# Decoder layer: the first query stack built in place, setup products moved between its score tiles, later stack transfers spread over two units

**Profiler page.** The page is one execution under the profiler, slowest core; times in us unless marked ns, Lnnn a source line. Parts: engine busy times, 40 slices in busy tenths (PEclk is TensorE's granted clock), DMA queues, the critical chain, the costliest instruction groups (busy, mean ns, idle before and its releaser), DMA issues.

```text
span 542.0 us, 10800 instructions
## 1 busy us (share of the span) xinstructions
PE 476.2 (88%) x3758; PEld 361.0 (67%) x3758; DVE 347.1 (64%) x802; ACT 221.7 (41%) x420; POOL 263.6 (49%) x369
## 2 busy tenths in 40 slices
PE   5769995998989988999999986897686899999994
PEld 5346563665756666666766654776575899999864
DVE  6455473775667757477773537786955776677764
ACT  1504352553445524455562214545234344444350
POOL 8300561665457636477573614673275740172064
PEclk9955796999999999799996897898877999999998
DMA  8480083000920029001101480000011232243122
GB/s 312 147 174 1 2 164 72 2 2 3 182 53 3 3 48 189 2 4 31 55 3 39 132 347 22 1 1 1 0 41 58 90 108 69 70 123 95 40 82 75
DMA packets 34273, 38.57 MB, mean 71 GB/s; under 512 B 4428, under 2 KB 25708, under 8 KB 33708
## 3 DMA queue, kind: packets, MB, share of 16 engines
q1 hardware_dynamic: 31884, 30.66, 22.4%
q0 software_dynamic: 2336, 7.21, 3.8%
HBM read 14.57 MB, written 10.44 MB: 46 GB/s over the span
## 4 chain that ended last, share of the span: by engine, by line
PE 65%; DVE 12%; DMA 6%; SPq 5%; POOL 5%; issue 4%; ACT 2%; DVEq 0%; POOLq 0%
PE ps L1218 9%; PE ps L1197 8%; PE ps L1233 7%; PE ps L1406 7%; PE ps L1395 7%; SPq L329 4%; PE ps L1199 3%; DMA big<-mT 3%; PE ps L1164 3%; PE ps L1174 3%; PE ps L1151 3%; POOL probT L538 2%; PE ps L1169 2%; PE ps L1126 2%; PE ps L1344 2%
## 5 line engine op out<-in xcount | busy, mean ns | idle before, releaser
L771 DVE TENSOR_REDUCE negm<-ps 128x1 f32<-128x384 f32 (+3 forms) x176 | 106.3, 638 | 66.9 <-PE ps L1199 66.0
L625 ACT ACTIVATE probT<-ps 128x1024 f32<-128x1024 f32 (+3 forms) x128 | 87.9, 699 | 96.0 <-PE ps L1218 96.0
L491 POOL TENSOR_SCALAR_AFFINE_SELECT probT<-probT 128x256 f32<-128x256 f32 x128 | 53.5, 419 | 141.9 <-ACT probT L625 141.8
L1197 PE MATMUL ps<-lstack,big 96*128 96x128 f32 (+3 forms) x256 | 85.0, 407 | 6.4 <-DMA big<-qlo 6.4
L1218 PE MATMUL ps<-big,lstack 98*128 98x512 f32 (+3 forms) x256 | 79.0, 402 | 11.4 <-DMA big<-mT 10.6
L1218 PEld LDWEIGHTS ps<-big,lstack 98*128 98x128 f32 x256 | 44.3, 204 | 40.8 <-issue 24.3
L1197 PEld LDWEIGHTS ps<-lstack,big 96*128 96x128 f32 x256 | 56.4, 223 | 8.8 <-DMA big<-qlo 4.0
L538 POOL DMA_INDIRECT probT<-y_slots,posi x32 | 30.7, 960 | 64.9 <-DMA y_slots<-ystage 55.7
L1199 PE MATMUL ps<-mask_qk,identb 128*128 128x128 bf16 x256 | 61.9, 248 | 0.0
L477 POOL TENSOR_TENSOR early<-probT 128x768 f32<-128x768 f32 x32 | 58.2, 1819 | 0.0
L1395 PE MATMUL ps<-xslotT,f_upE 128*128 128x128 f32 x368 | 49.1, 277 | 2.4 <-DVE f_upE L1039 2.0
(11 more groups left out here) (163 smaller groups left out, 801.2 us busy)
## 6 DMA issues: line engine op xcount, KB each, us to landing
big<-qhi SPq DMA_DIRECT2D x24, 256.0 KB, 5.2
big<-qlo SPq DMA_DIRECT2D x12, 256.0 KB, 7.1
x_slots<-probT POOLq DMA_DIRECT2D x2, 1472.0 KB, 9.4
xg<-x_slots SPq DMA_DIRECT2D x46, 64.0 KB
y_slots<-ystage SPq DMA_DIRECT2D x46, 64.0 KB, 1.5
f_up<-in_wup SPq DMA_DIRECT2D x1, 2304.0 KB, 8.9
f_dn<-in_wdown SPq DMA_DIRECT2D x1, 2304.0 KB, 14.4
big<-qhi SPq DMA_DIRECT2D x8, 192.0 KB, 4.1
```

What stands on the lines that cost most here:

```text
L491: nc.gpsimd.affine_select(out=probT[:, n % PIECES, :, 0:P], in_=probT[:, n % PIECES, :, 0:P], compare_op=ALU.is_ge, fill=0.0, base=0, patt ...
L625: nc.scalar.activation(probT[:, n % PIECES, :, 0:w], ps[:, 2 + 2 * (n % 2):4 + 2 * (n % 2), 0:w], ACT.Exp).then_inc(s["probs_ready"], 1)
L771: nc.vector.tensor_reduce(neg_max[:, u % 2, j, heads[0]:heads[0] + nh], ps[:, score_bank(nn), 0:nh * w].rearrange("p (h n) -> p h n", h=nh ...
L1197: nc.tensor.matmul(ps[:, score_bank(nn), m * w:(m + 1) * w], qstack[b % 2][0:R3, h, j * P:(j + 1) * P], lstack[0:R3, b * L:b * L + w], sta ...
```

**Old kernel.**

| what | value |
|---|---|
| time, median of 3 runs (lowest to highest) | 538.58 us (537.21 to 544.58) |
| span of the profiled execution | 542.0 us |
| PE busy | 476.2 us (88%) |
| DVE busy | 347.1 us (64%) |
| ACT busy | 221.7 us (41%) |
| POOL busy | 263.6 us (49%) |
| chain that ended last | PE 65%, DVE 12%, DMA 6%, SPq 5%, POOL 5% |
| DMAs `big<-qhi` and `big<-qlo`, 256 KB each | 24 and 12, median 5.2 and 7.1 us to landing |
| granted TensorE clock at 20 to 30, 30 to 60, 60 to 100 us | 0.84, 0.50, 0.86 |
| PE busy at 80 to 90 us | 3.74 of 10 us |
| PE busy at 150 to 155 and 215 to 220 us | 2.85 and 2.85 of 5 us |

**Reference program.**

```python
# self-attention: 16 heads of 64, keys and values from a latent of 32; causal
h = layernorm(x)
q = einsum('bld,dhk->blhk', h, Wq)
latent = einsum('bld,dc->blc', h, Wkv_down)
k = einsum('blc,chk->blhk', latent, Wk_up)
v = einsum('blc,chk->blhk', latent, Wv_up)
p = softmax(where(causal, einsum('bqhd,bkhd->bhqk', q, k) / sqrt(64), finfo.min))
x = x + einsum('bqhd,hdo->bqo', einsum('bhqk,bkhd->bqhd', p, v), Wout)
# cross-attention: 8 heads of 64 over 77 context vectors of width 96
x = x + xattn(layernorm(x), ctx_768)
# router to the best 2 of 8 experts (sigmoid), hidden 512, squared relu, and one shared expert
x = x + ffn(layernorm(x))
```

**Modification.** The stack of the first unit is written directly: weights with the 32 columns of a head three times over (`w_q0`) give a product of 96 rows, which ScalarE copies into `qstack`, and VectorE subtracts to leave the low part in the last 32 rows. The other three query products of batch 0, the latent product and the transposes of batches 1 to 3 come between the 11 score tiles of unit 0, and the 12 later normalisations go from VectorE to GpSimd. The score tiles no longer run 8 ahead before unit 0; unit 0 now has 19 of them in its slots instead of 11. Of the other three groups' twelve DMAs in batch 0, GpSimd issues four. For the later batches SyncE issues four of the twelve DMAs after the first unit, and the other eight a unit later, after the maxima of the third unit. The two products that fold the weights alternate instead of following each other.

```diff
-        FIRST_USES = [("latT", 0)] + [("q", (0, g)) for g in range(G)] + [("lat", 0)]
+        FIRST_USES = [("latT", 0)] + [("q0", i) for i in range(HG)]
+        BETWEEN = {2: ("q", (0, 1)), 4: ("q", (0, 2)), 6: ("q", (0, 3)), 7: ("lat", 0)}
+        BETWEEN.update({8 + b - 1: ("xT", b) for b in range(1, B)})
...
+        PER_FIRST = [0, 2, 3, 3, 3, 2, 3, 3]
...
-            lo = NS * (u + 1) + LEAD + sum(PER[:t])
-            return [divmod(n, NS) for n in range(lo, min(lo + PER[t], NS * NU))]
+            per = PER if u else PER_FIRST
+            lo = (NS * (u + 1) + LEAD if u else NS) + sum(per[:t])
+            return [divmod(n, NS) for n in range(lo, min(lo + per[t], NS * NU))]
...
+        def stack_part(b, row, part, i):
+
+            lo = 0 if b else 1
+            q = qstack[b % 2]
+            dst = q[row:row + LD, :, :].rearrange("p (g i) t -> p g i t", i=HG)[:, lo:G, i, :]
+            return dst.bitcast(F32), part[i * LD:(i + 1) * LD, lo:G, :].bitcast(F32)
...
+            def stack_high(b, row):
+
+                sp.wait_ge(s["qhi_ready"], G * (b + 1) - 1)
+                for i in range(HG):
+                    dst, src = stack_part(b, row, qhi, i)
+                    sp.dma_start(dst, src).then_inc(s[f"qstack{b % 2}"], 16)
+
+            def stack_low(b):
+
+                sp.wait_ge(s["misc_free"], MISC[("q", (b, G - 1))] + 1)
+                for i in range(HG):
+                    dst, src = stack_part(b, 2 * LD, qlo, i)
+                    sp.dma_start(dst, src).then_inc(s[f"qstack{b % 2}"], 16)
...
-            stack(0)
+            stack_high(0, 0)
+            stack_low(0)
             mrows(0)
             for u in range(NU - 1):
                 b, g = divmod(u, G)
                 mrows(u + 1)
                 if g == 0 and b + 1 < B:
-                    stack(b + 1)
+                    if b >= 1:
+                        sp.wait_ge(s["scoresT_ready"], ITEMS * G * b)
+                    stack_high(b + 1, 0)
+                if g == 1 and b + 1 < B:
+                    stack_high(b + 1, LD)
+                    stack_low(b + 1)
...
+            for t in range(2 * TB, NT):
+                first_norm(t)
+            pool.wait_ge(s["qhi_ready"], G - 1)
+            for i in range(HG):
+                dst, src = stack_part(0, LD, qhi, i)
+                pool.dma_start(dst, src).then_inc(s["qstack_mid"], 16)
...
-            for k in setup[:setup1]:
+            for k in setup[:2]:
+                evacuate(k)
+            act.wait_ge(s["setup_free"], 2)
+            for r in range(3):
+                nc.scalar.activation(w_q0[:, :, r * LD:(r + 1) * LD], wA[:, 0:P].rearrange("p (h c) -> p h c", c=LD), ACT.Copy
+                                     ).then_inc(s["first_qw_ready"], 1)
+            for k in setup[2:setup1]:
                 evacuate(k)
...
+                elif kind == "q0":
+                    act.wait_ge(s["misc_full"], i + 1)
+                    nc.scalar.activation(qstack[0][0:R3, a, :], pb[0:R3, :], ACT.Copy).then_inc(s["first_qhi_ready"], 1)
...
+                elif kind == "q0":
+                    dve.wait_ge(s["first_qhi_ready"], a + 1)
+                    low = qstack[0][2 * LD:R3, a, :]
+                    nc.vector.tensor_tensor(low, pb[2 * LD:R3, :], low.bitcast(F32), ALU.subtract
+                                            ).then_inc(s["misc_free"], 1)
...
-            for n in range(NS + LEAD):
-                maxes(*divmod(n, NS))
-                if n == NS - 1:
-                    split_max(0)
+            for k in range(NS):
+                maxes(0, k)
+                if k in BETWEEN:
+                    misc(BETWEEN[k])
+            split_max(0)
...
+            def build_A():
+
+                pe.wait_ge(s["wA_in"], 32)
+                for i in range(H // 2):
+                    for a in range(2):
+                        r = a * HD
+                        last = nc.tensor.matmul(ps[:, SETUP_BANK[a], i * LD:(i + 1) * LD], w_qT[r:r + HD, i, :],
+                                                w_kT[r:r + HD, i, :], start=True, stop=True)
+                        if i == H // 2 - 1:
+                            last.then_inc(s["setup_full"], 1)
...
-            for n in range(NS + LEAD):
-                scores(*divmod(n, NS))
-                if n == NS + 1:
-                    misc(("m", 0))
+            for use in FIRST_USES[:BEFORE]:
+                misc(use)
+            pe.wait_ge(s["consts"], 3)
+            for k in range(NS):
+                scores(0, k)
+                if k in BETWEEN:
+                    misc(BETWEEN[k])
+            for k in setup[setup1:]:
+                build(k)
+            misc(("m", 0))
```

More of the change, by code:

```diff
@@ L81, in decoder_layer @@
         w_out = early_part(2 * L, H // 2, D)
+        w_q0 = early_part(4 * L, HG, R3)
         w_kv3 = sb("w_kv3", [P, R3])
@@ L139, in decoder_layer @@
         for names in (
-                "x0_in x_in wA_in wkv_in wB_in cross_w_in router_w_in ffn_w_in qstack_first qstack0 qstack1 max_rows0 max_rows1 slot_x_in0 slot_x_in1 slot_x_in2 slot_x_in3",
+                "x0_in x_in wA_in wkv_in wB_in cross_w_in router_w_in ffn_w_in qstack_mid qstack0 qstack1 max_rows0 max_rows1 slot_x_in0 slot_x_in1 slot_x_in2 slot_x_in3",
                 "values_out0 values_out1 values_out2 values_out3 values_back slot_y_out0 slot_y_out1 slot_y_out2 slot_y_out3 y_out",
                 "pool_order consts slots_zeroed scattered0 scattered1",
-                "var_ready std_ready xn_ready x2_rstd_ready x2n_ready x3n_ready",
+                "var_ready std_ready first_rstd_ready xn_ready x2_rstd_ready x2n_ready x3n_ready",
                 "setup_full setup_free csetup_full csetup_free latent_w_ready",
@@ L157, in decoder_layer @@
                 "outputs_ready outputs_drained",
-                "misc_full misc_free qhi_ready latT_hi_ready",
+                "misc_full misc_free qhi_ready first_qw_ready first_qhi_ready latT_hi_ready",
                 "x2nT_full x2nT_free cross_scores_ready cross_shifted cross_exp_ready cross_rsum_ready",
@@ L182, in decoder_layer @@
         PER = [1, 0, 2, 2, 0, 2, 2, 2]
+        PER_FIRST = [0, 2, 3, 3, 3, 2, 3, 3]
         LEAD = 8
         def score_bank(n):
-            return n % 6 if n < NS + LEAD else n % 2
+            return n % 4 if n < NS else n % 2
         def score_tiles(u, t):
-            lo = NS * (u + 1) + LEAD + sum(PER[:t])
-            return [divmod(n, NS) for n in range(lo, min(lo + PER[t], NS * NU))]
+            per = PER if u else PER_FIRST
+            lo = (NS * (u + 1) + LEAD if u else NS) + sum(per[:t])
+            return [divmod(n, NS) for n in range(lo, min(lo + per[t], NS * NU))]
         ITEMS = 8
@@ L205, in slot_misc @@
                 uses.append(("den", u - 1))
-            if t == MAXES_AT and u + 1 < NU:
+            if t == (MAXES_AT if u else MAXES_AT + 1) and u + 1 < NU:
                 uses.append(("m", u + 1))
@@ L217, in slot_misc @@
             return uses
-        FIRST_USES = [("latT", 0)] + [("q", (0, g)) for g in range(G)] + [("lat", 0)]
+        FIRST_USES = [("latT", 0)] + [("q0", i) for i in range(HG)]
+        BETWEEN = {2: ("q", (0, 1)), 4: ("q", (0, 2)), 6: ("q", (0, 3)), 7: ("lat", 0)}
+        BETWEEN.update({8 + b - 1: ("xT", b) for b in range(1, B)})
+        BEFORE = len(FIRST_USES)
+        FIRST_USES += [BETWEEN[k] for k in sorted(BETWEEN)]
         LAST_USES = [("den", NU - 1), ("spread", NU - 1), ("out", B - 1)]
@@ L278, in decoder_layer @@
         setup1 = len(setup)
-        setup += [("xT", i) for i in range(1, B)] + [("B", 0), ("B", 1)]
+        setup += [("B", 0), ("B", 1)]
         SETUP = {k: i for i, k in enumerate(setup)}
@@ L292, in slot_csetup @@
             return csetup[m * n // slots:(m + 1) * n // slots] if m >= 0 else []
-        SETUP_BANKS = 6
+        SETUP_BANK = [0, 1, 2, 4, 5]
         ROOTS = [(0, TB), (TB, NT), (0, NT - TB), (NT - TB, NT), (0, HT), (HT, NT)]
+        STACKED = [16 * HG * n for n in (2, 3, 5, 6)]
+        def stack_part(b, row, part, i):
[3 more added lines that the diff above has]
+            return dst.bitcast(F32), part[i * LD:(i + 1) * LD, lo:G, :].bitcast(F32)
         @block.sync
@@ L412, in chain, with first_norm @@
                 pool.wait_ge(s["pool_order"], chained[0])
+            def first_norm(t):
+                nc.gpsimd.tensor_scalar(xn[:, t, :], xs[:, t, :], mv[:, t, 0:1], rstd[:, t:t + 1], ALU.subtract, ALU.mult
+                                        ).then_inc(s["xn_ready"], 1)
             chain(nc.gpsimd.memset(lstack[R3:RM, :].bitcast(F32), 1.0))
@@ L430, in _ @@
                                     pattern=[[-1, P]], channel_multiplier=1).then_inc(s["consts"], 1)
+            pool.wait_ge(s["first_rstd_ready"], 1)
+            for t in range(TB, 2 * TB):
+                first_norm(t)
             pool.wait_ge(s["consts"], 3)
@@ L555, in evacuate @@
                 act.wait_ge(s["setup_full"], i + 1)
```

(83 more changed lines are left out.)

**After the run.** Run time went up by 2.8%.

| what | before | after |
|---|---|---|
| time, median of 4 runs (lowest to highest) | 537.89 us (537.12 to 544.58) | 552.76 us (548.76 to 556.27) |
| ratio, with its 95% interval | | 1.0285 (1.0233 to 1.0337) |
| span of the profiled execution | 542.0 us | 554.5 us |
| PE busy | 476.2 us (88%) | 472.8 us (85%) |
| DVE, ACT, POOL busy | 347.1, 221.7, 263.6 us | 345.5, 224.5, 276.2 us |

A forecast was written before the change was run, and what follows sets the result against it. The prediction took TensorE to bound the self-attention, broken by waits for DMAs filling the query stack or its maxima. Start 4 us gained, later stacks zero: 538.6 less 4 is about 534.5 us, range 526 to 541.

The forecast's parts named there:

- Three such waits cost about what the three removed ones cost; I put this part at zero: Later batches' stacks: about 4 us wait per stack replaces the waits for maxima, 10.6 us in all; zero, within 3 us.
- The forecast for batch 2: Batch 2's stack: eight DMAs issued after 149 us land at about 161; first score tile, due at 156.7, waits about 4.
- the unlikely case: Later stacks: each new stack wait exceeds 4 us, then a half-clock stretch costing some 3 us; 543 us in all.
- I put it at 4 us gained: The start: transposed scores begin at about 42 us, 5.5 earlier, but eight tiles move into unit 0; net 4 us gained.
- the removed idle of 3.8 us: The start: TensorE idle of 3.8 us that the change removes, counted as what is left of the gain.
- a new idle: The start: TensorE idle before the first maxima, to be subtracted from the gain; no size given.
- the strongest way to the other side: Later stacks: three stack waits over 4 us, each followed by half clock costing some 3 us, eating the start's gain: 543 us.

**Why the prediction was wrong.**

The forecast was 534.5 us, 4 us faster; measured were 552.76 us against 537.89, slower by 2.85% (2.33 to 3.37).

**The main cause**, about 10 of the 15 us: of the twelve DMAs that fill a later batch's query stack, the change issues eight after the row maxima of the third unit, and they land too late for the next batch's first score tile. The start costs the rest, about 5.5 us. The proof of the first is in how many stand behind the maxima. With all twelve issued together ahead of the maxima, and the start of the change kept, the kernel took 543.64 us (ratio 1.0103). With eight ahead and four behind it took 528.66 us (ratio 0.9835). With four ahead and eight behind, as the change has it, it took 552.76 us (ratio 1.0285). In the last two all DMAs and all arithmetic are the same; TensorE's waits for DMAs in the later batches are 2.1 us in the one and 16.8 in the other, and the three units in which these waits fall take 40.0 us and 62.6 us.

**"Three such waits cost about what the three removed ones cost; I put this part at zero": the step that failed.** The mechanism was foreseen, its size was not: measured with the start left as it was, this term was 6.5 us (1.2%, 0.4 to 2.0) instead of zero, and with the new start about 10.
- The forecast for batch 2 had the stack land 13.5 us after the copy of the maxima, and a wait of 4 us. It landed 15.0 us after (153.18 to 168.20 us): the first of the eight was issued 2.0 us after the copy instead of 1.5, and the eight took 13.0 us from there instead of 12. Wanted 9.4 us after the copy, they made the tile wait 5.65 us; the three waits were 5.0, 5.65 and 6.1.
- Even three waits of 4.3 us are 12.9 us, 2.3 above the 10.6 they replaced. The prediction rounded that to nothing.
- The clock was left to the unlikely case. Before, two of the three removed waits were followed by a granted clock near 0.50 (those of 6.3 and of 2.2 us), and the third, of 2.15 us, by 1.00. After, all three were followed by half clock (stretches at 0.64 and 0.50 behind the waits that began at 162.5 and 231.5 us). With wait and clock together the three units take 8.0 us more; 6.2 of them are the longer waits, so most of the loss is wait, and the clock adds the smaller part.
- The Trainium skill, "TensorE: Matmul & The Clock Gate", section "What's actually happening", says that the default state is throttled and activity releases the throttle; the trace agrees for these two waits, with 0.64 and 0.50 behind them, and less so at the start, where the clock stayed at 0.50 from 44 to 64 us while TensorE was busy for 18.5 of the 20 us.

**"I put it at 4 us gained", for the start: wrong in sign.** The forecast took the removed idle of 3.8 us as the gain. With the later stacks as they were, the new start made the kernel 1.0% slower (0.66 to 1.4), 5.5 us. What the runs show of it:
- The other three groups' query products stand between the score tiles. The prediction had the last of them done at about 28 us; their stack was issued from 30.47 us, against 25.95 before, so that it lands later by about as much. With eight score tiles of the second unit ahead of the first unit again, the first of these tiles waited 8.4 us for this stack and started at 44.69 us; before the change it started at 39.68. These 5.0 us are close to the measured 5.5; that they are its cause is argued from the traces and not shown. The edit that moves the products ahead of the tiles let the first transposed scores begin at 40.48 instead of 45.24 us, but its gain in time, 0.9805 of the kernel before against 0.9835 without the edit, is within the intervals.
- The maxima wait behind this stack. TensorE stood idle for 8.51 us until 44.83 us, where 3.8 and 0.8 us of idle stood before; the prediction had named a new idle but gave it no number. The Trainium skill, "DMA: Bandwidth & Descriptors", section "Queues, rings and completion order", says that each DMA engine takes its descriptors in ring order; by that rule a small transfer waits for the large ones in front, and the trace agrees, with 5.0 us from the issue at 39.82 us to the scores that wait for it; with nothing in front of it on the queue (later stacks of eight and four, batch 2), it was 3.7 us, and no wait.
- The 3.5 us by which the first tile came earlier bought nothing. By 35.9 us before and 35.8 us after, TensorE had done the same work: the prologue's products and 11 tiles.
- Where the eight tiles stand is not the cause. With later stacks of eight and four, the kernel took 528.95 us with them ahead of the first unit again, against 528.66 with them inside it (ratios 0.9846 and 0.9835).

**What was right:** the waits for the maxima vanished in the later batches, and the strongest way to the other side was the one that came, waits for the stack with half clock behind them; but it was priced at 543 us, and slower by over 2% had a chance of 0.04.

Open: how the start's 5.5 us divide, and whether the start still costs anything once the later waits are gone. With eight and four the old start took 0.9801 of the kernel before (0.9693 to 0.9908), the new start 0.9835 (0.9784 to 0.9886), and the new start with the products ahead 0.9805 (0.972 to 0.9889); these are within the spread of the runs.

**What to carry to other kernels.**

When a group of DMAs is spread to let a small urgent one pass, count the bytes that remain behind it, and compare their landing with the first instruction that reads them. Put as much ahead as fits in the time before the urgent one is ready: here eight of twelve took the wait away, and four of twelve made a longer one. A unit that is built earlier gains nothing when the thing that ends the start is another transfer, which the earlier work now holds back.

**What the runs showed of the hardware.**

- The granted clock came back at very different times in the same program text. From 40 to 60 us the changed kernel had 0.51, and the one with later stacks of eight and four had 0.83, though both ran the same start; the first unit took 30.0 us in the one and 25.0 in the other. In the changed kernel TensorE was busy for 18.5 of the 20 us from 44 to 64 us, at 0.50 (the clock is the last but two of the columns):

```profile
44.00:64.00 20.00, 18.50 (x58) 10.94 (x59) 8.52 (x15) 7.02 (x10) 5.58 (x7) 0.50 0.00 0
```

  A single trace of such a start can be 5 us off, so times are compared by the medians.
- The change alternates two series of products that contract over 64 rows each, in the upper and the lower half of the partitions. The 32 products took 3.63 us instead of 6.20. The Trainium skill, "TensorEngine Tiling (Array Packing)", section "Theoretical Speedup", gives up to 2 times for a small dimension of 64; the trace agrees, with 1.7. Nothing came of it here, as ScalarE copied the result only at 12.70 us, behind a square root that waits for other data:

```profile
6.10 3.63 PE L1182 MATMUL ps<-w_kT,early 64*128 64x32 f32 x32 [6.10 <-DMA w_kT<-in_wkT]
...
12.58 0.21 ACT L583 ACTIVATE rstd<-rstd 128x12 f32<-128x12 f32 x1 [6.29 <-DVE rstd L778]
12.70 0.64 ACT L593 ACTIVATE wA<-ps 128x256 f32<-128x256 f32 x2
```
